# Two graph convolutions: constants in a PSUM bank, five pre-activation banks, and another order of work

## The chip, the cores and the metric

One core of a Trainium2 chip runs the whole program. The metric is the device time in microseconds (us) of one execution, and lower is better. The engines named below are TensorE (PE in the profile; PEld is its weight load), VectorE (DVE), ScalarE (ACT), GpSimd (POOL) and SyncE (SP). Each runs its own list of instructions in order and waits on semaphores.

## The reference, cut to what matters

The model is a graph network on 6,250 nodes and 206,250 edges, with 128 features. It runs `mesh_conv` twice, then an attention layer and a second attention network. The change touches the two `mesh_conv` calls alone:

```
def group_norm(x, gamma, beta, num_groups=G, eps=1e-05):
    xr = x.reshape(n, num_groups, c // num_groups)
    mu = xr.mean(-1, keepdims=True)
    var = ((xr - mu) ** 2).mean(-1, keepdims=True)
    xn = (xr - mu) * jax.lax.rsqrt(var + eps)
    return xn.reshape(n, c) * gamma + beta

def mesh_conv(x, src, dst, ea, w1, b1, g, bt, w2, b2):
    m = jnp.concatenate([x[dst], x[src], ea], axis=-1) @ w1 + b1
    m = jax.nn.silu(group_norm(m, g, bt))
    m = m @ w2 + b2
    out = jax.ops.segment_sum(m, dst, num_segments=n)
    return out / jnp.clip(cnt, 1.0)[:, None]
```

Edges are sorted by destination. Eight groups of 16 features are normalized for each edge.

## The kernel before, in words

`conv_edges` is run once for each convolution. It walks the edges in 101 batches of 2,048; a batch is four quads (k = 0 to 3), and a quad is four tiles of 128 edges, that is one 128x512 tile. In what follows b is the batch being finished, `nxt` the one after it, and `after` the one after that. All five engines run the same loop over batches, each with its own list:

- **GpSimd** fetches the source rows: four indirect DMAs per quad into `gath` (L533), twelve quads deep. It waits only for the pre-activation that last read the slot.
- **SyncE** loads `win` (the destination window), `places`, `cols` and `ea`.
- **TensorE** has two jobs. `pre_activation(b, k)` fills one PSUM bank `z` from the edge attributes (L551), from four products of one-hot matrices with `win` (L555), and from the gathered rows (L558); it then raises `z_ready`. `sum_up(b, k)` multiplies the messages `m` with the one-hot matrix `hot` into `sums` (L567), once ScalarE has raised `m_ready`.
- **ScalarE** squares `z` (`square`, L597), applies Silu to `u` and so makes `m` (L614), and copies the sums into the accumulator `acc` (`copies`, L605 and L607, eight instructions per quad).
- **VectorE** makes the one-hot matrices (`one_hot_T` L643, `one_hot` L682), sums the squares (`variance` L650), finds the inverse standard deviation of a whole batch by Newton steps (`inverse_std`, L664 to L676, on 128x128 tiles), and for each quad does `normalize` (L691, reads `z`), `scale` (L698, gamma) and `shift` (L703, beta, raises `u_ready`).

The order is written out by hand, in one function `step(b, nxt, after)` for each engine. VectorE's list finishes batch b while it takes the variances of `nxt`: `variance(nxt, 3)` stands between `normalize(b, 3)` and `scale(b, 3)`, and the Newton steps of `nxt` follow, mixed with `shift(b, 3)` and three one-hots, ahead of `normalize(nxt, 0)`. TensorE does three pre-activations of `nxt` in a row, then `sum_up(b, 0)`, then a pre-activation of `after`, then the three other sums. ScalarE does Silu of a quad first and then a square:

```
for k in range(BQ):
    g = b.quad(k)
    done(act, u_ready, g + 1)
    act.activation(m[:, k, :], u[:, k % 2, :], ACT.Silu).then_inc(m_ready, 1)
    if nxt and k + 1 < BQ:
        square(nxt, k + 1)
    elif after:
        square(after, 0)
    if k > 0:
        copies(b, k - 1, starts)
```

PSUM has eight banks here: six `z` and two `sums`. A pre-activation waits until `normalize` has read the same bank six quads earlier.

Of the kernel before, what the change touches and what calls it, by code (L numbers as in the profile page):

```python
# [11 lines left out]
P = 128  # L12
# [13 lines left out]
QT = 4  # L26
TB = 16
BQ = TB // QT
# [440 lines left out]
def conv_edges(nc, l, w, C, D, acc):  # L469
# [3 lines left out]
    gamma, beta = row(C, f"c{l}_g"), row(C, f"c{l}_bt")  # L473
    GQ, PQ = RB * BQ, 6
    WQ = GQ
    ZQ, SQ, RC = 6, 2, 2 * RB
    with Stage(nc, f"conv{l}") as st:
        cols = st.sb("cols", [P, RC, 2 * TB])
        gath = st.sb("gath", [P, GQ, QT, P])
# [4 lines left out]
        hotT = st.sb("hotT", [P, PQ, QE])  # L484
        hot = st.sb("hot", [P, BQ, QT, P])
        sq = st.sb("sq", [P, 2, QE])
        var, tmp = st.sb("var", [P, TB * H0]), st.sb("tmp", [P, TB * H0])
        rstd = st.sb("rstd", [P, RB, TB * H0])
        u = st.sb("u", [P, 2, QE])
        m = st.sb("m", [P, BQ, QE])  # L490
        z = [st.ps(f"z{n}", [P, QE]) for n in range(ZQ)]
        sums = [st.ps(f"sums{n}", [P, QE]) for n in range(SQ)]

        meta_landed = [st.sem(f"meta_landed{c}") for c in range(RB)]
        gath_landed = [st.sem(f"gath_landed{n}") for n in range(GQ)]
# [5 lines left out]
        sq_ready, m_ready, placed = (st.sem(n) for n in ("sq_ready", "m_ready", "placed"))  # L501
        cleared = st.sem("cleared")
        zeroed = st.sem("zeroed")
        META = 3 * 16
        NEWTON = 12
        block = st.ctx.enter_context(nc.Block())

        @block.sync
# [30 lines left out]
        @block.tensor  # L539
        def _(pe):  # L540
            pe.sem_inc(z_ready, HEAD)
            pe.sem_inc(sums_ready, HEAD)
            pe.wait_ge(zeroed, 2)

            def pre_activation(b, k):
                s6, s12 = (b.c * BQ + k) % PQ, b.c * BQ + k
                zb = z[s12 % ZQ]
                if k == 1 or b.quad(k) < ZQ:
                    done(pe, hotT_ready, b.quad(k) + 1)
                done(pe, normed, b.quad(k) - ZQ + 1)  # L550
                nc.tensor.matmul(zb[:, :], ea[:, b.c, :], wblock[:, k * QT:(k + 1) * QT, :].rearrange("p t f -> p (t f)"),  # L551
                                 start=True, stop=False, skip_group_check=True)
                pe.wait_ge(win_landed[s12], (b.q + 1) * QT * 16)
                for t in range(QT):
                    nc.tensor.matmul(zb[:, t * P:(t + 1) * P], hotT[:, s6, t * P:(t + 1) * P], win[:, s12, t, :],  # L555
                                     start=False, stop=False, skip_group_check=True)
                pe.wait_ge(gath_landed[s12], (b.q + 1) * QT * 16)
                mm = nc.tensor.matmul(zb[:, :], C["ident"][:, :], gath[:, s12, :, :].rearrange("p t f -> p (t f)"),  # L558
                                      start=False, stop=True, skip_group_check=True)
                mm.then_inc(z_ready, 1)  # L560

            def sum_up(b, k):
                so, g = k % SQ, b.quad(k)
                done(pe, m_ready, g + 1)
                done(pe, placed, 2 * (g - SQ + 1) * QT)
                for t in range(QT):
                    mm = nc.tensor.matmul(sums[so][:, t * P:(t + 1) * P], m[:, k, t * P:(t + 1) * P], hot[:, k, t, :],  # L567
                                          start=True, stop=True)
                mm.then_inc(sums_ready, 1)

            def step(b, nxt, after):

                if nxt:
                    pre_activation(nxt, 1)
                    pre_activation(nxt, 2)
                    pre_activation(nxt, 3)
                sum_up(b, 0)
                if after:
                    pre_activation(after, 0)
                sum_up(b, 1)  # L580
                sum_up(b, 2)
                sum_up(b, 3)
            for k in range(BQ):
                pre_activation(Batch(0, 0), k)
            pre_activation(Batch(0, 1), 0)
            run_batches(pe, step)

        @block.scalar
        def _(act):
            for s in (sq_ready, m_ready, placed):  # L590
                act.sem_inc(s, HEAD)

            def square(b, k):
                g, s2 = b.quad(k), k % 2
                done(act, z_ready, g + 1)
                done(act, var_ready, g - 2 + 1)
                act.activation(sq[:, s2, :], z[(b.c * BQ + k) % ZQ][:, :], ACT.Square, scale=D0 ** -0.5).then_inc(sq_ready, 1)  # L597

            def copies(b, k, starts):
                g, so = b.quad(k), k % SQ  # L600
                done(act, sums_ready, g + 1)
                for t in range(QT):
                    n0 = starts[k * QT + t]
                    done(act, placed, 2 * (g * QT + t))
                    act.activation(acc[:, bass.ds(n0, 1)], sums[so][:, t * P:t * P + 1], ACT.Identity,  # L605
                                   bias=acc[:, bass.ds(n0, 1)]).then_inc(placed, 1)
                    act.copy(acc[:, bass.ds(n0 + 1, P - 1)], sums[so][:, t * P + 1:(t + 1) * P]).then_inc(placed, 1)  # L607

            def step(b, nxt, after):
                starts = starts_of(nc, C, ACT_ENGINE, b)  # L610
                for k in range(BQ):
                    g = b.quad(k)
                    done(act, u_ready, g + 1)
                    act.activation(m[:, k, :], u[:, k % 2, :], ACT.Silu).then_inc(m_ready, 1)  # L614
                    if nxt and k + 1 < BQ:
                        square(nxt, k + 1)
                    elif after:
                        square(after, 0)
                    if k > 0:
                        copies(b, k - 1, starts)  # L620
                copies(b, BQ - 1, starts)
            act.wait_ge(cleared, 1)
            for k in range(BQ):
                square(Batch(0, 0), k)
            square(Batch(0, 1), 0)
            run_batches(act, step)

        @block.vector
        def _(dve):
            for s in (hotT_ready, hot_ready, var_ready, normed, scaled, u_ready, newton):  # L630
                dve.sem_inc(s, HEAD)
            nc.vector.memset(ea[:, :, :], 0.0).then_inc(zeroed, 1)
            nc.vector.tensor_tensor(wblock[:, :, :], bc(C["wrep"][:, (l - 1) * P:l * P].unsqueeze(1), [P, TB, P]),
                                    bc(C["own"][:, :].unsqueeze(2), [P, TB, P]), ALU.mult).then_inc(zeroed, 1)
            nc.vector.memset(acc[:, :], 0.0).then_inc(cleared, 1)

            def one_hot_T(b, k):

# [15 lines left out]
            def inverse_std(b, first_link, last_link):  # L654
# [5 lines left out]
                for n in range(first_link, last_link):  # L660
                    if n == 0:
                        done(dve, var_ready, b.quad(BQ))
                        done(dve, normed, (b.i - RB + 1) * BQ)
                        ins = nc.vector.tensor_scalar(var[:, :], var[:, :], EPS, None, ALU.add)  # L664
                    else:
                        done(dve, newton, b.i * NEWTON + n)
                        if n == 1:
                            ins = nc.vector.tensor_scalar(yi, xi, 1, None, ALU.logical_shift_right)
                        elif n == 2:
                            ins = nc.vector.tensor_scalar(yi, yi, -1.0, MAGIC, ALU.mult, ALU.add)  # L670
                        elif n % 3 == 0:
                            ins = nc.vector.tensor_tensor(tmp[:, :], y, y, ALU.mult)
                        elif n % 3 == 1:
                            ins = nc.vector.scalar_tensor_tensor(tmp[:, :], tmp[:, :], -0.5, var[:, :], ALU.mult, ALU.mult)
                        else:
                            ins = nc.vector.scalar_tensor_tensor(y, tmp[:, :], 1.5, y, ALU.add, ALU.mult)  # L676
                    ins.then_inc(newton, 1)

            def one_hot(b, k):

                done(dve, sums_ready, b.quad(k) - BQ + 1)
                nc.vector.tensor_tensor(hot[:, k, :, :], bc(C["iota_row"][:, :].unsqueeze(1), [P, QT, P]),  # L682
                                        bc(cols[:, b.i % RC, k * QT:(k + 1) * QT].unsqueeze(2), [P, QT, P]), ALU.is_equal)\
                  .then_inc(hot_ready, 1)

            def normalize(b, k):
                done(dve, m_ready, b.quad(k) - 2 + 1)
                if k == 0:
                    done(dve, newton, (b.i + 1) * NEWTON)
                r = rstd[:, b.c, k * QT * H0:(k + 1) * QT * H0].unsqueeze(2)  # L690
                nc.vector.tensor_tensor(u[:, k % 2, :].rearrange("p (g w) -> p g w", w=D0),  # L691
                                        z[(b.c * BQ + k) % ZQ][:, :].rearrange("p (g w) -> p g w", w=D0),
                                        bc(r, [P, QT * H0, D0]), ALU.mult).then_inc(normed, 1)

            def scale(b, k):
                done(dve, normed, b.quad(k) + 1)
                ut = u[:, k % 2, :].rearrange("p (t f) -> p t f", f=P)
                nc.vector.tensor_tensor(ut, ut, bc(gamma.unsqueeze(1), [P, QT, P]), ALU.mult).then_inc(scaled, 1)  # L698

            def shift(b, k):  # L700
                done(dve, scaled, b.quad(k) + 1)
                ut = u[:, k % 2, :].rearrange("p (t f) -> p t f", f=P)
                nc.vector.tensor_tensor(ut, ut, bc(beta.unsqueeze(1), [P, QT, P]), ALU.add).then_inc(u_ready, 1)  # L703

            def step(b, nxt, after):

# [1220 lines left out]
```

## Time and profile before

| what | value |
|---|---|
| median of 3 runs | 9498.83 us (9497.66 to 9503.5) |
| the profiled execution's own time | 9485.96 us |
| its span, first to last instruction | 9484.3 us |
| mean granted TensorE clock | 0.893 of full |
| POOL busy | 6545.8 us (69%) |
| PE busy | 7248.4 us (76%) |
| DVE busy | 6653.2 us (70%) |
| ACT busy | 4194.0 us (44%) |

Busy time is an average over stages of different kinds. The first convolution's gathers run from 199 us to 2363 us after the start, and the second's from 2514 us to 4670 us; the rest of the span belongs to the other layers, which the change doesn't touch. A DMA that GpSimd issues counts as its instruction in the views of engines, since its descriptors are made there.

### The profile page before, as it was taken

The page shows a single profiled execution, that of the slowest core. Times are in us where ns is not written, and L with a number is a line of the kernel's source. Part 1 is how long each engine was busy: PE and PEld are TensorE (multiplying, and loading weights), DVE is VectorE, ACT ScalarE, POOL GpSimd, SP SyncE. Part 2 cuts the span into 40 slices and gives each one's busy share as a digit, 9 for nine tenths or more (in the row PEclk, how much of TensorE's full clock was granted, in tenths as well). Part 3 has the DMA queues.
Part 4 walks back from the last instruction along what each step waited for, and adds up shares of the span by engine and source line. Part 5 has one row for each costly group of instructions (what it writes and reads, how often), then busy time and mean ns, then how long its engine had stood idle before and what let it go on. Part 6 is the DMA issues. An engine that isn't in the chain of part 4 may idle for free. (4 is left out here: it accounts for less than half of the span.)

```text
span 9484.3 us, 177103 instructions
## 1 busy us (share of the span) xinstructions
PE 7248.4 (76%) x44314; PEld 5824.4 (61%) x44314; DVE 6653.2 (70%) x13926; ACT 4194.0 (44%) x19386; POOL 6545.8 (69%) x6618
## 2 busy tenths in 40 slices
PE   2777777777577777777657777777746999999994
PEld 2555555555455555555546666666635999999993
DVE  5778777777677778878776666666665555555556
ACT  0455555555355555555413333333322555555552
POOL 5777777777377777777537777777704777777770
PEclk7999999999798999999879888898866999999996
DMA  5444444443344444444356666666624666666663
GB/s 138 132 126 126 126 126 126 127 127 108 88 128 126 127 127 128 126 126 126 87 163 193 192 192 190 191 194 192 190 72 107 146 145 145 145 145 146 145 146 90
DMA packets 1667933, 1322.98 MB, mean 139 GB/s; under 512 B 578730, under 2 KB 1444339, under 8 KB 1666782
## 3 DMA queue, kind: packets, MB, share of 16 engines
q1 hardware_dynamic: 1427212, 770.46, 29.6%
q0 software_dynamic: 237088, 539.87, 21.9%
q8 instruction: 360, 5.90, 0.3%
q14 instruction: 663, 5.43, 0.2%
q10 hardware_dynamic: 2610, 1.32, 0.1%
HBM read 1250.67 MB, written 60.09 MB: 138 GB/s over the span
## 5 line engine op out<-in xcount | busy, mean ns | idle before, releaser
L533 POOL DMA_INDIRECT conv_gath<-b,plan x3232 | 3336.0, 1032 | 1148.7 <-issue 979.9
L900 POOL DMA_INDIRECT gat_gath<-g,idx x1616 | 1541.0, 954 | 738.6 <-issue 491.8
L900 POOL DMA_INDIRECT attn_gath<-kv,plan x1616 | 1542.1, 954 | 677.2 <-issue 482.7
L605 ACT ACTIVATE acc<-conv_sums,acc 128x1 f32 x3232 | 847.2, 262 | 1727.3 <-PE conv_sums L567 1359.7
L558 PE MATMUL conv_z<-conv_gath,ident 128*128 128x512 f32 x1616 | 917.1, 651 | 632.5 <-DMA conv_gath<-b,plan 631.3
L567 PEld LDWEIGHTS conv_sums<-conv_hot,conv_m 128*128 128x128 f32 x6464 | 956.2, 224 | 621.2 <-ACT conv_m L614 403.8
L567 PE MATMUL conv_sums<-conv_hot,conv_m 128*128 128x128 f32 x6464 | 1005.1, 313 | 359.8 <-ACT conv_m L614 359.8
L555 PEld LDWEIGHTS conv_z<-conv_win,conv_hotT 128*128 128x128 f32 x6464 | 925.1, 206 | 457.2 <-issue 457.2
L650 DVE TENSOR_REDUCE conv_var<-conv_sq 128x32 f32<-128x512 f32 x808 | 549.6, 680 | 775.1 <-ACT conv_sq L597 775.0
L1029 ACT COPY small<-attn_smalls 40x127 f32 x1616 | 417.6, 258 | 1311.5 <-PE attn_smalls L973 1273.2
L551 PE MATMUL conv_z<-conv_wblock,conv_ea 128*128 128x512 f32 x1616 | 938.8, 666 | 34.2 <-DVE conv_hotT L643 33.3
L555 PE MATMUL conv_z<-conv_win,conv_hotT 128*128 128x128 f32 x6464 | 911.8, 287 | 0.0
L607 ACT COPY acc<-conv_sums 128x127 f32 x3232 | 838.5, 259 | 5.5
L921 PE MATMUL gat_p_edge<-weta,plan 128*128 128x136 f32 x3232 | 729.4, 313 | 34.2 <-DMA plan<-in_xeT 18.5
L959 PE MATMUL attn_sums<-attn_hot,attn_val 128*128 128x128 f32 x3232 | 526.4, 314 | 257.8 <-DVE attn_val L1176 252.9
L1107 DVE TENSOR_TENSOR attn_prod<-attn_p_q,attn_gath 128x512 f32<-128x512 f32 x404 | 279.0, 691 | 619.4 <-DMA attn_gath<-kv,plan 520.6
L1010 ACT COPY gat_edge<-gat_p_edge 128x272 f32<-128x272 f32 x808 | 323.1, 400 | 837.1 <-PE gat_p_edge L923 680.6
L558 PEld LDWEIGHTS conv_z<-conv_gath,ident 128*128 128x128 f32 x1616 | 253.9, 198 | 706.1 <-DMA conv_gath<-b,plan 705.6
L614 ACT ACTIVATE conv_m<-conv_u 128x512 f32<-128x512 f32 x808 | 514.0, 636 | 366.1 <-DVE conv_u L703 231.7
L959 PEld LDWEIGHTS attn_sums<-attn_hot,attn_val 128*128 128x128 f32 x3232 | 460.4, 220 | 312.7 <-DVE attn_val L1176 309.8
L682 DVE TENSOR_TENSOR conv_hot<-iota_row,conv_cols 128x512 f32<-128x512 bf16 x808 | 550.8, 682 | 47.3 <-PE conv_sums L567 47.0
L703 DVE TENSOR_TENSOR conv_u<-conv_u,rows 128x512 f32<-128x512 f32 x808 | 557.6, 690 | 21.0
(361 smaller groups left out, 15443.7 us busy)
## 6 DMA issues: line engine op xcount, KB each, us to landing
conv_win<-a SPq DMA_DIRECT2D x3232, 64.0 KB
conv_places<-places SPq DMA_DIRECT2D x202, 512.0 KB
attn_win<-q SPq DMA_DIRECT2D x1616, 64.0 KB
plan<-in_xeT SPq DMA_DIRECT2D x404, 256.0 KB
conv_gath<-b,plan POOLq DMA_INDIRECT x3232
attn_places<-places SPq DMA_DIRECT2D x101, 512.0 KB
plan<-places SPq DMA_DIRECT2D x404, 128.0 KB
attn_gath<-kv,plan POOLq DMA_INDIRECT x1616
```

What stands on the lines that cost most here:

```text
L533: pool.indirect_dma_start(gath[:, b.c * BQ + k, t, :], None, b_table, bass.IndirectOffsetOnAxis(ap=C["src"][:, b.quad(k) * QT + t:b.quad(k ...
L551: nc.tensor.matmul(zb[:, :], ea[:, b.c, :], wblock[:, k * QT:(k + 1) * QT, :].rearrange("p t f -> p (t f)"), start=True, stop=False, skip_ ...
L555: nc.tensor.matmul(zb[:, t * P:(t + 1) * P], hotT[:, s6, t * P:(t + 1) * P], win[:, s12, t, :], start=False, stop=False, skip_group_check= ...
L558: mm = nc.tensor.matmul(zb[:, :], C["ident"][:, :], gath[:, s12, :, :].rearrange("p t f -> p (t f)"), start=False, stop=True, skip_group_c ...
L567: mm = nc.tensor.matmul(sums[so][:, t * P:(t + 1) * P], m[:, k, t * P:(t + 1) * P], hot[:, k, t, :], start=True, stop=True)
L605: act.activation(acc[:, bass.ds(n0, 1)], sums[so][:, t * P:t * P + 1], ACT.Identity, bias=acc[:, bass.ds(n0, 1)]).then_inc(placed, 1)
L607: act.copy(acc[:, bass.ds(n0 + 1, P - 1)], sums[so][:, t * P + 1:(t + 1) * P]).then_inc(placed, 1)
L682: nc.vector.tensor_tensor(hot[:, k, :, :], bc(C["iota_row"][:, :].unsqueeze(1), [P, QT, P]), bc(cols[:, b.i % RC, k * QT:(k + 1) * QT].uns ...
L703: nc.vector.tensor_tensor(ut, ut, bc(beta.unsqueeze(1), [P, QT, P]), ALU.add).then_inc(u_ready, 1)
L900: pool.indirect_dma_start(gath[:, b.c * BQ + k, t, :], None, table, bass.IndirectOffsetOnAxis(ap=rows, axis=0))\
L921: nc.tensor.matmul(et, xeT[:, s4, e], C["weta"][:, :], start=True, stop=False, skip_group_check=True)
L959: mm = nc.tensor.matmul(sums[so][:, t * P:(t + 1) * P], val[:, s2, t, :], hot[:, s2, t, :], start=True, stop=True)
```

## The change

Four things are edited in `conv_edges`. VectorE copies gamma, beta and the row of node numbers into one PSUM bank `p_vec`, in which a Newton scratch tile `tmp` also lies; `scale`, `shift` and `one_hot` read their second input there. That bank is taken from `z`, which has five left, and the bank is picked by the quad's number. The Newton iteration becomes ten instructions in place of twelve. And the order of TensorE and ScalarE is written anew: each quad of `nxt` comes just ahead of the same quad of b.

```
-    ZQ, SQ, RC = 6, 2, 2 * RB
+    ZQ, SQ, RC = 5, 2, 2 * RB
...
+        p_vec = st.ps("p_vec", [P, 512])
+        gammas, betas, iota, tmp = (p_vec[:, n * P:(n + 1) * P] for n in range(4))
...
-        NEWTON = 12
+        NEWTON = 10
...
             def pre_activation(b, k):
-                zb = z[s12 % ZQ]
-                if k == 1 or b.quad(k) < ZQ:
-                    done(pe, hotT_ready, b.quad(k) + 1)
+                zb = z[b.quad(k) % ZQ]
+                done(pe, hotT_ready, b.quad(k) + 1)
                 done(pe, normed, b.quad(k) - ZQ + 1)
...
             def step(b, nxt, after):
-                if nxt:
-                    pre_activation(nxt, 1)
-                    pre_activation(nxt, 2)
-                    pre_activation(nxt, 3)
-                sum_up(b, 0)
-                if after:
-                    pre_activation(after, 0)
-                sum_up(b, 1)
-                sum_up(b, 2)
-                sum_up(b, 3)
+                for k in range(BQ):
+                    if nxt:
+                        pre_activation(nxt, k)
+                    sum_up(b, k)
...
         def _(act):
                 for k in range(BQ):
                     g = b.quad(k)
+                    if nxt:
+                        square(nxt, k)
                     done(act, u_ready, g + 1)
                     act.activation(m[:, k, :], u[:, k % 2, :], ACT.Silu).then_inc(m_ready, 1)
-                    if nxt and k + 1 < BQ:
-                        square(nxt, k + 1)
-                    elif after:
-                        square(after, 0)
                     if k > 0:
                         copies(b, k - 1, starts)
...
         def _(dve):
+            nc.vector.tensor_copy(gammas, gamma).then_inc(constants, 1)
+            nc.vector.tensor_copy(betas, beta).then_inc(constants, 1)
+            nc.vector.tensor_copy(iota, C["iota_row"][:, :]).then_inc(constants, 1)
             nc.vector.memset(acc[:, :], 0.0).then_inc(cleared, 1)
+            dve.wait_ge(constants, 3)
...
-                        elif n % 3 == 0:
-                            ins = nc.vector.tensor_tensor(tmp[:, :], y, y, ALU.mult)
-                        elif n % 3 == 1:
-                            ins = nc.vector.scalar_tensor_tensor(tmp[:, :], tmp[:, :], -0.5, var[:, :], ALU.mult, ALU.mult)
+                        elif n in (3, 7):
+                            ins = nc.vector.tensor_tensor(tmp, y, y, ALU.mult)
+                        elif n == 4:
+                            ins = nc.vector.tensor_tensor(ratio[:, :], tmp, var[:, :], ALU.mult)
+                        elif n == 5:
+                            ins = nc.vector.scalar_tensor_tensor(tmp, ratio[:, :], -10.0 / 3.0, ratio[:, :], ALU.add, ALU.mult)
+                        elif n == 6:
+                            ins = nc.vector.scalar_tensor_tensor(y, tmp, 5.0, y, ALU.add, ALU.mult)
+                        elif n == 8:
+                            ins = nc.vector.scalar_tensor_tensor(tmp, tmp, -0.5 * 0.375 ** 3, var[:, :], ALU.mult, ALU.mult)
                         else:
-                            ins = nc.vector.scalar_tensor_tensor(y, tmp[:, :], 1.5, y, ALU.add, ALU.mult)
+                            ins = nc.vector.scalar_tensor_tensor(y, tmp, 1.5 * 0.375, y, ALU.add, ALU.mult)
...
-                nc.vector.tensor_tensor(hot[:, k, :, :], bc(C["iota_row"][:, :].unsqueeze(1), [P, QT, P]),
+                nc.vector.tensor_tensor(hot[:, k, :, :], bc(iota.unsqueeze(1), [P, QT, P]),
...
-                nc.vector.tensor_tensor(ut, ut, bc(gamma.unsqueeze(1), [P, QT, P]), ALU.mult).then_inc(scaled, 1)
+                nc.vector.tensor_tensor(ut, ut, bc(gammas.unsqueeze(1), [P, QT, P]), ALU.mult).then_inc(scaled, 1)
...
-                nc.vector.tensor_tensor(ut, ut, bc(beta.unsqueeze(1), [P, QT, P]), ALU.add).then_inc(u_ready, 1)
+                nc.vector.tensor_tensor(ut, ut, bc(betas.unsqueeze(1), [P, QT, P]), ALU.add).then_inc(u_ready, 1)
```

VectorE's own `step` is not edited, so the order of its work is the same but for the two Newton steps.

The first place is TensorE's list in the middle of the first convolution, before. A `z` row group of three is one pre-activation, and a `sums` row is one `sum_up`:

```order
L551 MATMUL conv1_z4<-conv1_wblock,conv1_ea 128x512
L555 MATMUL conv1_z4<-conv1_win,conv1_hotT 128x128 x4
L558 MATMUL conv1_z4<-conv1_gath,ident 128x512
L551 MATMUL conv1_z5<-conv1_wblock,conv1_ea 128x512
L555 MATMUL conv1_z5<-conv1_win,conv1_hotT 128x128 x4
L558 MATMUL conv1_z5<-conv1_gath,ident 128x512
L567 MATMUL conv1_sums0<-conv1_hot,conv1_m 128x128 x4
L551 MATMUL conv1_z0<-conv1_wblock,conv1_ea 128x512
L555 MATMUL conv1_z0<-conv1_win,conv1_hotT 128x128 x4
L558 MATMUL conv1_z0<-conv1_gath,ident 128x512
L567 MATMUL conv1_sums1<-conv1_hot,conv1_m 128x128 x4
L567 MATMUL conv1_sums0<-conv1_hot,conv1_m 128x128 x4
```

The same place of TensorE's list in the changed kernel, whose line numbers are three higher:

```order
L554 MATMUL conv1_z0<-conv1_wblock,conv1_ea 128x512
L558 MATMUL conv1_z0<-conv1_win,conv1_hotT 128x128 x4
L561 MATMUL conv1_z0<-conv1_gath,ident 128x512
L570 MATMUL conv1_sums0<-conv1_hot,conv1_m 128x128 x4
L554 MATMUL conv1_z1<-conv1_wblock,conv1_ea 128x512
L558 MATMUL conv1_z1<-conv1_win,conv1_hotT 128x128 x4
L561 MATMUL conv1_z1<-conv1_gath,ident 128x512
L570 MATMUL conv1_sums1<-conv1_hot,conv1_m 128x128 x4
L554 MATMUL conv1_z2<-conv1_wblock,conv1_ea 128x512
L558 MATMUL conv1_z2<-conv1_win,conv1_hotT 128x128 x4
L561 MATMUL conv1_z2<-conv1_gath,ident 128x512
L570 MATMUL conv1_sums0<-conv1_hot,conv1_m 128x128 x4
```

Sums and pre-activations now alternate: every pre-activation but the first of a batch has a sum of the batch before it right ahead of it.

The second place is the start of a batch in ScalarE's list, before (an ISA row is a register load or the like for the copy that follows it):

```order
L614 ACTIVATE conv1_m<-conv1_u 128x512
L597 ACTIVATE conv1_sq<-conv1_z3 128x512
L614 ACTIVATE conv1_m<-conv1_u 128x512
L597 ACTIVATE conv1_sq<-conv1_z4 128x512
L605 ISA
L605 ACTIVATE acc1<-conv1_sums0,acc1 128x1
```

The same place in the changed kernel:

```order
L593 ACTIVATE conv1_sq<-conv1_z3 128x512
L612 ACTIVATE conv1_m<-conv1_u 128x512
L593 ACTIVATE conv1_sq<-conv1_z4 128x512
L612 ACTIVATE conv1_m<-conv1_u 128x512
L601 ISA
L601 ACTIVATE acc1<-conv1_sums0,acc1 128x1
```

The square of a quad of the next batch has moved from behind a Silu to ahead of the Silu of the same quad number.

## Rows read from the trace of the kernel before

**Rows 1.** Waits, 400 to 1900 us (70 batches): waiter <- waited for: us, times, longest.
```profile
POOL conv_gath L533 <- issue: 341.0, 1119, 0.3
DVE conv_var L650 <- ACT conv_sq L597: 262.9, 71, 4.6
```

**Rows 2.** Groups of instructions, first convolution (199 to 2363 us): busy, mean ns | idle ahead.
```profile
L533 POOL DMA_INDIRECT conv_gath<-b,plan x1616 | 1671.9, 1035 | 505.6 <-issue 489.8 <-DVEq L631 13.3 <-PE conv_z L558 2.4
...
L605 ACT ACTIVATE acc<-conv_sums,acc 128x1 f32 x1584 | 415.2, 262 | 856.8 <-PE conv_sums L567 676.9 <-ACT acc L607 21.1 <-issue 8.1
...
L682 DVE TENSOR_TENSOR conv_hot<-iota_row,conv_cols 128x512 f32<-128x512 bf16 x400 | 272.7, 682 | 23.0 <-PE conv_sums L567 22.8
L691 DVE TENSOR_TENSOR conv_u<-conv_z,conv_rstd 128x512 f32<-128x512 f32 x398 | 270.3, 679 | 0.1
...
L664 DVE TENSOR_SCALAR conv_var<-conv_var 128x128 f32<-128x128 f32 x100 | 22.2, 222 | 0.0
```

**Rows 3.** Timeline, 1010.5 to 1014.8 us: start, us, engine and operation.
```profile
1010.71 0.68 DVE L650 TENSOR_REDUCE conv_var<-conv_sq 128x32 f32<-128x512 f32 x1
...
1011.78 0.67 DVE L691 TENSOR_TENSOR conv_u<-conv_z,conv_rstd 128x512 f32<-128x512 f32 x1
1011.91 0.94 POOL L533 DMA_INDIRECT conv_gath<-b,plan  x1 [0.30 <-issue]
...
1012.98 0.68 DVE L698 TENSOR_TENSOR conv_u<-conv_u,rows 128x512 f32<-128x512 f32 x1
1013.16 1.31 POOL L533 DMA_INDIRECT conv_gath<-b,plan  x1 [0.30 <-issue]
...
1013.69 0.69 DVE L703 TENSOR_TENSOR conv_u<-conv_u,rows 128x512 f32<-128x512 f32 x1
```

**Rows 4.** Timeline, the end of a batch on VectorE, 1000 to 1011 us.
```profile
1000.66 0.60 ACT L597 ACTIVATE conv_sq<-conv_z 128x512 f32<-128x512 f32 x1
...
1001.29 0.69 DVE L650 TENSOR_REDUCE conv_var<-conv_sq 128x32 f32<-128x512 f32 x1 [3.91 <-ACT conv_sq L597]
...
1002.63 0.68 DVE L703 TENSOR_TENSOR conv_u<-conv_u,rows 128x512 f32<-128x512 f32 x1
...
1006.93 0.29 DVE L672 TENSOR_TENSOR conv_tmp<-conv_rstd 128x128 f32<-128x128 f32 x1
...
1007.58 0.29 DVE L676 SCALAR_TENSOR_TENSOR conv_rstd<-conv_tmp,conv_rstd 128x128 f32<-128x128 f32 x1
...
1010.10 0.69 DVE L703 TENSOR_TENSOR conv_u<-conv_u,rows 128x512 f32<-128x512 f32 x1
```

**Rows 5.** Timeline, TensorE and ScalarE, 1029 to 1042 us.
```profile
1029.27 0.64 ACT L614 ACTIVATE conv_m<-conv_u 128x512 f32<-128x512 f32 x1
...
1029.80 0.60 ACT L597 ACTIVATE conv_sq<-conv_z 128x512 f32<-128x512 f32 x1
...
1029.97 1.62 PE L567 MATMUL conv_sums<-conv_hot,conv_m 128*128 128x128 f32 x8 [1.87 <-ACT conv_m L614]
...
1031.38 1.92 PE L551 MATMUL conv_z<-conv_wblock,conv_ea 128*128 128x512 f32 x2
...
1035.24 1.02 PE L551 MATMUL conv_z<-conv_wblock,conv_ea 128*128 128x512 f32 x2
...
1036.10 1.05 PE L555 MATMUL conv_z<-conv_win,conv_hotT 128*128 128x128 f32 x8
...
1036.99 1.02 PE L558 MATMUL conv_z<-conv_gath,ident 128*128 128x512 f32 x2
...
1038.05 0.60 ACT L597 ACTIVATE conv_sq<-conv_z 128x512 f32<-128x512 f32 x1 [0.46 <-PE conv_z L558]
...
1040.46 1.05 PE L567 MATMUL conv_sums<-conv_hot,conv_m 128*128 128x128 f32 x8
...
1041.35 1.02 PE L551 MATMUL conv_z<-conv_wblock,conv_ea 128*128 128x512 f32 x2
```

**Rows 6.** Windows, one stretch: us; PE, PEld, DVE, ACT, POOL busy; PEclk, DMA share, GB/s.
```profile
1030.50:1033.91 3.41, 3.41 (x12) 2.38 (x11) 3.38 (x7) 2.59 (x14) 2.80 (x3) 0.50 0.29 82
```

More of the change, by code:

```diff
@@ L486, in conv_edges @@
         sq = st.sb("sq", [P, 2, QE])
-        var, tmp = st.sb("var", [P, TB * H0]), st.sb("tmp", [P, TB * H0])
+        var, ratio = st.sb("var", [P, TB * H0]), st.sb("ratio", [P, TB * H0])
         rstd = st.sb("rstd", [P, RB, TB * H0])
@@ L503, in conv_edges @@
         zeroed = st.sem("zeroed")
+        constants = st.sem("constants")
         META = 3 * 16
-        NEWTON = 12
+        NEWTON = 10
         block = st.ctx.enter_context(nc.Block())
@@ L571, in step @@
             def step(b, nxt, after):
-                if nxt:
-                    pre_activation(nxt, 1)
-                    pre_activation(nxt, 2)
-                    pre_activation(nxt, 3)
-                sum_up(b, 0)
-                if after:
-                    pre_activation(after, 0)
-                sum_up(b, 1)
-                sum_up(b, 2)
-                sum_up(b, 3)
+                for k in range(BQ):
+                    if nxt:
+                        pre_activation(nxt, k)
+                    sum_up(b, k)
             for k in range(BQ):
                 pre_activation(Batch(0, 0), k)
-            pre_activation(Batch(0, 1), 0)
             run_batches(pe, step)
@@ L596, in square @@
                 done(act, var_ready, g - 2 + 1)
-                act.activation(sq[:, s2, :], z[(b.c * BQ + k) % ZQ][:, :], ACT.Square, scale=D0 ** -0.5).then_inc(sq_ready, 1)
+                act.activation(sq[:, s2, :], z[b.quad(k) % ZQ][:, :], ACT.Square, scale=D0 ** -0.5).then_inc(sq_ready, 1)
             def copies(b, k, starts):
@@ L624, in _ @@
                 square(Batch(0, 0), k)
-            square(Batch(0, 1), 0)
             run_batches(act, step)
@@ L691, in normalize @@
                 nc.vector.tensor_tensor(u[:, k % 2, :].rearrange("p (g w) -> p g w", w=D0),
-                                        z[(b.c * BQ + k) % ZQ][:, :].rearrange("p (g w) -> p g w", w=D0),
+                                        z[b.quad(k) % ZQ][:, :].rearrange("p (g w) -> p g w", w=D0),
                                         bc(r, [P, QT * H0, D0]), ALU.mult).then_inc(normed, 1)
```

## Prediction, made before the changed kernel was run

> **What bounds the kernel now.** I read the page first: GpSimd is busy for 69% of the span, and in the table of engines no engine looks full. So the question is what GpSimd waits for. In the waits over 70 batches of the first convolution, its idle time ahead of a gather stands under "issue", 0.3 us each time, and it waits for nothing else that counts [rows 1]. The groups say the same for the whole convolution: 1616 gathers of 1.035 us with 489.8 / 1616 = 0.303 us between them, and 2.4 us in all spent on a pre-activation bank [rows 2]. GpSimd therefore runs back to back and sets the pace: 16 x 1.338 = 21.4 us per batch. The others follow. VectorE waits 262.9 / 70 = 3.8 us per batch for a square [rows 1]; that is slack which exists because the gathers are slow, and the number to keep in mind for what a new order may use up.
>
> The gathers are themselves stretched. In the timeline the shortest takes 0.94 us: the one at 1011.91 ran beside VectorE's `normalize` (L691), which reads one operand in PSUM and one in SBUF. The next took 1.31 us; it began 0.18 us into a `scale` (L698), which has two SBUF inputs [rows 3]. This is what the constants' bank aims at: the mean of 1.035 us has 0.095 us of such stretch in it, at most 3232 x 0.095 = 307 us in both convolutions. The Trainium skill has the rule behind it (SBUF — State Buffer, Who interferes with whom): a VectorE instruction with two SBUF inputs contends with a GpSimd instruction that reads SBUF, one with at most one SBUF input does not. The two gathers just named agree; by the rule alone the kernel would come out faster, which is the first rival below.
>
> **The change part by part: the order.** I expect the gathers to stop being the bound, since the new lists of TensorE and ScalarE close a loop that the old ones left open. ScalarE now does `square(nxt, k)` and only then Silu of (b, k). The square needs `pre_activation(nxt, k)`, which stands behind `sum_up(b, k-1)` in TensorE's list, which needs Silu of (b, k-1). So from one Silu to the next everything is in series. Step by step, at the full clock, as starts [rows 5]:
>
> - Silu to the sum that waits for it: 1029.27 to 1029.97, 0.70.
> - Sum to the next L551: 1040.46 to 1041.35, 0.89.
> - L551 to L555: 1035.24 to 1036.10, 0.86.
> - L555 to L558: 1036.10 to 1036.99, 0.89.
> - L558 to the square that waits for it: 1036.99 to 1038.05, 1.06.
> - Square to the next Silu: I take the 0.53 by which ScalarE spaces a Silu and a square, 1029.27 to 1029.80.
>
> From Silu to square it is 4.40, and 4.93 to the next Silu. Before, three pre-activations ran ahead of the first sum, so a sum and the squares were not linked quad by quad.
>
> **The batch's end** is longer. Silu of (nxt, 0) needs the Newton steps of `nxt`, and these need `variance(nxt, 3)` and so the last square. From that square to the variance it is 1000.66 to 1001.29, 0.63. From the variance to the start of `shift(nxt, 0)` it is 1001.29 to 1010.10, 8.81, and the shift takes 0.69 [rows 4]. Two of the small Newton instructions go: 1006.93 to 1007.58 is two of them, 0.65. So 8.81 + 0.69 - 0.65 = 8.85, and 0.04 to the Silu, the gap between the L558 that ends at 1038.01 and its square [rows 5]. Square to Silu across the batch's end: 0.63 + 8.85 + 0.04 = 9.52 us.
>
> **Sum.** A batch is three passes from Silu to square, two from square to Silu, and the end: 3 x 4.40 + 2 x 0.53 + 9.52 = 23.8 us. That is 2.4 us more than 21.4, and 100 intervals in each of two convolutions make 200 x 2.37 = 474 us. On the profiled execution's own 9486 us this gives 9960; the median of the runs shown is 13 us higher, so 9970 for a median.
>
> **What this hides.** Faster gathers are then worth nothing: at 0.94 + 0.303 us a batch's sixteen take 19.9 us, and GpSimd would wait near 4 us per batch for `z_ready`. They would be worth something again if the loop came below 21.4 us. The ring of five banks costs nothing in this order: `pre_activation(nxt, k+1)` needs `normalize(b, k)`, which lies ahead of the Silu and the sum it is already queued behind. VectorE's own way through a quad is the next to be late: variance to the end of the next quad's shift, 1010.71 to 1014.38, is 3.67 [rows 3], with 0.63 and 0.04 it is 4.34 against 4.93. At the batch's end ScalarE is nearly late: Silu of (b, 3) starts about 0.63 + 2.02 + 0.04 = 2.7 us after the last square (the shift at 1002.63 ends at 1003.31, 2.02 after the variance [rows 4]), then come sixteen copies of 0.26 [rows 2], and TensorE needs 0.70 + 0.89 + 0.86 + 0.89 + 1.02 = 4.4 for the next z; both end near 7.1, ahead of 9.52. The wait for `hotT_ready` at every quad asks for a one-hot made a quad or more earlier. The three constant copies stand once in each convolution's start; at a few tenths of a microsecond each they make about 1 us, which I leave out.
>
> **PSUM operands.** Before, no VectorE instruction of the convolutions writes PSUM. The nearest row, L691, reads PSUM and takes 679 ns against 682 for L682 from SBUF [rows 2], so I take no change. The seven small Newton instructions that touch `tmp` are the less certain ones, as they wait on each other: from 0.29 [rows 4] down to the 0.22 of L664 [rows 2], or as much up, is 7 x 0.07 = 0.5 us per batch either way, 100 us in all. The Trainium skill speaks against the bank here (VectorE: DVE Perf Modes, The TRN2 errata — SBUF-src ops pay a fixed extra latency per instruction): it puts 120 fixed cycles on a PSUM source and 58 on SBUF, an estimated 0.065 us; over the fourteen such instructions between the variance and the shift that would add 0.9 us per batch and make it about 10150. L691 against L682 doesn't show it.
>
> **The rivals.** First, *the loop is hidden and the gathers still bind*. It has the 3.8 us of VectorE's slack for it. Gathers between 1.243 and 1.338 us, part of the stretch left by the Newton steps with two SBUF inputs and by the one-source operations: I take 20.2 us per batch, 240 us less, 9260 as a median. It decides once a batch's chain is under 21.4 us, that is if the end of 9.52 were 7.1 or less, or each quad 0.8 shorter. The steps above are all forced by order or data, so I see no place where that would come from.
>
> Second, *the clock makes it worse*. TensorE's granted clock was 0.50, the 1.2 GHz level, from 1030.50 to 1033.91 [rows 6]; ahead of it the sum at 1029.97 had waited 1.87 us, and an L551 inside it took 1.92 in place of 1.02 [rows 5]. In the new order TensorE idles about 3.4 us before `sum_up(b, 3)`. A slow stretch that follows falls on that sum and on the first pre-activation of `after`, which with 1.7 us more end near 8.8 and are still just covered by 9.52: I charge nothing. If it falls on `sum_up(nxt, 0)` and what follows, all of 3.41 / 2 = 1.7 us is on the path: 25.5 us per batch, 340 us more, 10310.
>
> Third, *the change doesn't do what it says*: the gathers stay at 1.035 us. Then the loop, not they, still sets 23.8 us, and the time is the forecast's.
>
> **How the numbers follow.** The forecast has 0.65 and the third rival, which gives the same time, 0.12: together 0.77 at 9970, by itself 9850 to 10090, the 0.5 us either way and some hundredths per hand-over. The clock has 0.12 and ends at 10310. The gathers' rival has 0.09 with 9260. About 0.02 is left for a chain that lands by chance at today's pace. The range of 9850 to 10310 takes in the forecast and the clock and leaves out some 2 in 10. About 0.2% is what a measurement of this kernel can tell from no change, 19 us; slower by more has 0.77 + 0.12 = 0.89, faster 0.09, the same 0.02.
>
> **What the profile would show.** Right: a batch every 23.8 us; gathers near 0.95 to 1.0 us with GpSimd waiting on `z_ready` for some 3 to 4 us per batch; each L558 followed by a square that waited for it, and each sum waiting for its Silu, four times a batch; VectorE waiting for squares about 7 us per batch, since its own work takes 21.4 - 3.8 - 0.65 = 17 of the 23.8. Wrong: GpSimd still back to back, or squares that find their `z` ready. It would also be wrong if the end of a batch, variance to shift, is far from 8.85 us, or if slow stretches of the clock come more often than once a batch and lie on the sums.

## The result, and the profile after

The changed kernel takes 10000.35 us (median of 4 runs, 9998.43 to 10006.08) against 9501.17 for the kernel before on the same chip: a ratio of 1.0529, 95% interval 1.0515 to 1.0542. It is slower by 499 us; forecast were 9970 us, and 474 us from the longer batches. The profiled execution has a span of 9997.8 us and a mean granted clock of 0.904.

Waits of the changed kernel, 400 to 1900 us, which hold 62.5 batches (250 sums, four a batch; us in total, times, longest):

```profile
ACT conv_sq L593 <- PE conv_z L561: 554.5, 245, 5.5
PE conv_sums L570 <- ACT conv_m L612: 460.2, 250, 3.4
DVE conv_var L647 <- ACT conv_sq L593: 448.2, 189, 3.7
POOL conv_gath L537 <- issue: 275.8, 905, 0.3
POOL conv_gath L537 <- PE conv_z L561: 240.8, 113, 5.2
```

Against [rows 1], GpSimd is no longer back to back: it waits 240.8 / 62.5 = 3.9 us per batch for a pre-activation. The sums wait for a Silu 250 times, four times a batch, and 245 of the 250 squares wait for their `z`. VectorE waits 448.2 / 62.5 = 7.2 us per batch for squares, where it was 3.8.

Groups of the changed kernel, 199 to 2600 us (busy, mean ns, idle ahead), which answer to [rows 2]:

```profile
L537 POOL DMA_INDIRECT conv_gath<-b,plan x1616 | 1561.3, 966 | 809.8 <-issue 441.0 <-PE conv_z L561 354.1 <-DVEq L624 14.6
...
L706 DVE TENSOR_TENSOR conv_u<-conv_u,conv_p_vec 128x512 f32<-128x512 f32 x395 | 270.7, 685 | 10.2
L694 DVE TENSOR_TENSOR conv_u<-conv_z,conv_rstd 128x512 f32<-128x512 f32 x396 | 270.3, 683 | 0.1
L685 DVE TENSOR_TENSOR conv_hot<-conv_p_vec,conv_cols 128x512 f32<-128x512 f32 x396 | 270.0, 682 | 0.0
L701 DVE TENSOR_TENSOR conv_u<-conv_u,conv_p_vec 128x512 f32<-128x512 f32 x395 | 268.5, 680 | 3.4
...
L673 DVE SCALAR_TENSOR_TENSOR conv_p_vec<-conv_ratio 128x128 f32<-128x128 f32 x99 | 29.7, 300 | 3.4
```

The bank of constants did what it says: a gather takes 0.966 us in place of 1.035, and the instructions that read it take 680 to 685 ns, no more than before. The gathers still have 26 ns of stretch on the 940 of the shortest. The gain does not reach the time, since GpSimd now waits for others.

Timeline of the changed kernel, one batch from its second square on (start, us, engine and operation):

```profile
1007.13 0.60 ACT L593 ACTIVATE conv_sq<-conv_z 128x512 f32<-128x512 f32 x1 [3.86 <-PE conv_z L561]
...
1007.62 0.62 ACT L612 ACTIVATE conv_m<-conv_u 128x512 f32<-128x512 f32 x1
...
1008.29 1.16 PE L570 MATMUL conv_sums<-conv_hot,conv_m 128*128 128x128 f32 x8 [1.21 <-ACT conv_m L612]
...
1009.29 1.02 PE L554 MATMUL conv_z<-conv_wblock,conv_ea 128*128 128x512 f32 x2
...
1010.15 1.05 PE L558 MATMUL conv_z<-conv_win,conv_hotT 128*128 128x128 f32 x8
...
1011.04 1.02 PE L561 MATMUL conv_z<-conv_gath,ident 128*128 128x512 f32 x2
...
1012.10 0.60 ACT L593 ACTIVATE conv_sq<-conv_z 128x512 f32<-128x512 f32 x1 [1.92 <-PE conv_z L561]
...
1012.60 0.62 ACT L612 ACTIVATE conv_m<-conv_u 128x512 f32<-128x512 f32 x1
...
1017.08 0.60 ACT L593 ACTIVATE conv_sq<-conv_z 128x512 f32<-128x512 f32 x1 [1.92 <-PE conv_z L561]
...
1017.71 0.69 DVE L647 TENSOR_REDUCE conv_var<-conv_sq 128x32 f32<-128x512 f32 x1 [3.69 <-ACT conv_sq L593]
...
1020.44 2.07 PE L570 MATMUL conv_sums<-conv_hot,conv_m 128*128 128x128 f32 x8 [3.40 <-ACT conv_m L612]
...
1022.30 1.82 PE L554 MATMUL conv_z<-conv_wblock,conv_ea 128*128 128x512 f32 x2
...
1025.86 0.69 DVE L706 TENSOR_TENSOR conv_u<-conv_u,conv_p_vec 128x512 f32<-128x512 f32 x1
1025.91 0.60 ACT L593 ACTIVATE conv_sq<-conv_z 128x512 f32<-128x512 f32 x1 [1.22 <-PE conv_z L561]
...
1026.58 0.63 ACT L612 ACTIVATE conv_m<-conv_u 128x512 f32<-128x512 f32 x1
...
1031.07 0.60 ACT L593 ACTIVATE conv_sq<-conv_z 128x512 f32<-128x512 f32 x1 [3.86 <-PE conv_z L561]
```

The loop is there to be read: square 1007.13, Silu 1007.62, sum 1008.29, the three parts of the next pre-activation, square 1012.10, Silu 1012.60, and the next square 4.98 us after the last at 1017.08. The batch's end follows: variance 1017.71, shift of the next batch at 1025.86, its Silu at 1026.58, 9.50 us after the last square. From one batch's second square to the next's it is 1031.07 - 1007.13 = 23.94 us. The sum at 1020.44 and the L554 at 1022.30 are slow: after 3.40 us of waiting the granted clock is 0.50, the 1.2 GHz level, from 1020.60 to 1023.90. They still end in time for the square at 1025.91, just ahead of the Silu that VectorE lets start at 1026.58.

This batch is typical. `inverse_std` starts once per batch with L661, and of the 200 distances from one L661 to the next, 100 in each convolution, 188 are 23.94 to 23.96 us; six are 25.1 to 25.8 us, and the mean is 23.99.

### The profile page after: what moved, and what is told of

It reads as the page before. It is cut to its first block and busy times, and to the rows that moved or that the text cites. A ratio compares the mean times of both kernels' runs of the same rounds, so it can differ in the third digit from the quotient of the medians.

```text
span 9997.8 us, 177307 instructions
## 1 busy us (share of the span) xinstructions
PE 7250.4 (73%) x44314; PEld 5670.8 (57%) x44314; DVE 6545.1 (65%) x13528; ACT 4224.3 (42%) x19386; POOL 6333.4 (63%) x6618
## 5 line engine op out<-in xcount | busy, mean ns | idle before, releaser
L537 POOL DMA_INDIRECT conv_gath<-b,plan x3232 | 3121.4, 966 | 1814.9 <-issue 882.1
L570 PE MATMUL conv_sums<-conv_hot,conv_m 128*128 128x128 f32 x6464 | 1032.3, 308 | 1493.1 <-ACT conv_m L612 1491.9
L570 PEld LDWEIGHTS conv_sums<-conv_hot,conv_m 128*128 128x128 f32 x6464 | 863.7, 208 | 2166.1 <-ACT conv_m L612 2164.0
L593 ACT ACTIVATE conv_sq<-conv_z 128x512 f32<-128x512 f32 x808 | 482.4, 597 | 1863.0 <-PE conv_z L561 1847.3
L558 PEld LDWEIGHTS conv_z<-conv_win,conv_hotT 128*128 128x128 f32 x6464 | 945.8, 210 | 471.8 <-issue 471.8
L554 PE MATMUL conv_z<-conv_wblock,conv_ea 128*128 128x512 f32 x1616 | 965.2, 684 | 34.4 <-DVE conv_hotT L640 34.4
L558 PE MATMUL conv_z<-conv_win,conv_hotT 128*128 128x128 f32 x6464 | 928.7, 291 | 0.0
L561 PE MATMUL conv_z<-conv_gath,ident 128*128 128x512 f32 x1616 | 843.3, 604 | 6.4 <-DMA conv_gath<-b,plan 6.4
L706 DVE TENSOR_TENSOR conv_u<-conv_u,conv_p_vec 128x512 f32<-128x512 f32 x808 | 553.7, 685 | 21.0
L701 DVE TENSOR_TENSOR conv_u<-conv_u,conv_p_vec 128x512 f32<-128x512 f32 x808 | 549.3, 680 | 7.1
```

What stands on the lines that cost most here:

```text
L537: pool.indirect_dma_start(gath[:, b.c * BQ + k, t, :], None, b_table, bass.IndirectOffsetOnAxis(ap=C["src"][:, b.quad(k) * QT + t:b.quad(k ...
L706: nc.vector.tensor_tensor(ut, ut, bc(betas.unsqueeze(1), [P, QT, P]), ALU.add).then_inc(u_ready, 1)
```

## The experiments

Three theories were put against each other: the loop (the new order puts Silu, sum, pre-activation and square in series), the ring (five banks make TensorE wait for a normalize) and the operands (VectorE is slower with PSUM operands).

**One pre-activation ahead of each sum.** The changed kernel, with TensorE's list alone edited:

```
-                for k in range(BQ):
-                    if nxt:
-                        pre_activation(nxt, k)
+                if nxt:
+                    pre_activation(nxt, 0)
+                for k in range(BQ):
+                    if nxt and k + 1 < BQ:
+                        pre_activation(nxt, k + 1)
                     sum_up(b, k)
```

> The changed kernel with one difference: TensorE does the pre-activation of the next quad ahead of each sum (0, 1, sum 0, 2, sum 1, 3, sum 2, sum 3). Loop theory (the new order puts Silu, sum, pre-activation and square of each quad in series): the series is cut, the gathers set the pace again at 16 x (0.966 + 0.303) = 20.3 us per batch, 1.1 us below before, so about 9280 us; VectorE's wait for squares falls from about 7 to about 4 us per batch. Ring theory (five banks make TensorE wait for a normalize): still 9900 or more, with waits of L554 for a normalize. Operand theory (VectorE's instructions with PSUM operands are what costs): still about 10000.

Measured: 9249.45 us, ratio 0.9743 (0.9727 to 0.976), 31 us under what the loop theory gave. Its groups and, below them, its waits, both 400 to 1900 us:

```profile
L537 POOL DMA_INDIRECT conv_gath<-b,plan x1187 | 1139.8, 960 | 361.9 <-issue 359.1 <-PE conv_z L561 2.8
...
L669 DVE TENSOR_SCALAR conv_rstd<-conv_rstd 128x128 int32<-128x128 int32 x74 | 28.6, 386 | 0.0
```
```profile
POOL conv_gath L537 <- issue: 359.1, 1178, 0.3
ACT conv_m L614 <- DVE conv_u L708: 280.2, 192, 2.1
DVE conv_var L649 <- ACT conv_sq L595: 254.1, 80, 4.2
```

GpSimd is back to back again, at 16 x (0.960 + 0.303) = 20.2 us per batch, and VectorE's wait is 254.1 / 74 = 3.4 us. All that was changed is where three pre-activations stand in one list, each one sum earlier: that cuts the series, and with it 751 us. The ring and operand theories fall with this run as causes of the slowdown, and the version is faster than both kernels. (On L669 see the last section.)

**The new order alone.** The kernel before, with the new `step` of TensorE and ScalarE; `hotT_ready` is waited for at every quad, as in the changed kernel:

```
-                if nxt:
-                    pre_activation(nxt, 1)
-                    pre_activation(nxt, 2)
-                    pre_activation(nxt, 3)
-                sum_up(b, 0)
...
+                for k in range(BQ):
+                    if nxt:
+                        pre_activation(nxt, k)
+                    sum_up(b, k)
...
+                    if nxt:
+                        square(nxt, k)
                     done(act, u_ready, g + 1)
```

> The kernel before with the new order of TensorE and ScalarE alone: six banks, constants in SBUF, twelve Newton instructions. Loop theory: as the changed kernel, plus two Newton instructions of 0.33 us at the end of a batch, 23.94 + 0.65 = 24.6 us per batch or a little more if the slow clock is no longer covered, so 10130 to 10330 us. Ring and operand theories: about 9500, the time of before, as neither cause is in it.

Measured: 10331.14 us, ratio 1.0882 (1.0863 to 1.09), 1 us over the upper end of what the loop theory gave. Its batches alternate between 24.93 and 26.27 us, from one L653 (the start of `inverse_std` here) to the next. In its timeline, the end of a batch and the first loop behind it in the long kind, and, from 1023.93 on, the end of a batch in the short kind:

```profile
997.65 0.60 ACT L589 ACTIVATE conv_sq<-conv_z 128x512 f32<-128x512 f32 x1 [1.91 <-PE conv_z L557]
...
1007.83 0.63 ACT L608 ACTIVATE conv_m<-conv_u 128x512 f32<-128x512 f32 x1 [0.73 <-DVE conv_u L692]
...
1008.51 1.42 PE L566 MATMUL conv_sums<-conv_hot,conv_m 128*128 128x128 f32 x8 [2.05 <-ACT conv_m L608]
...
1009.72 1.91 PE L550 MATMUL conv_z<-conv_wblock,conv_ea 128*128 128x512 f32 x2
...
1013.98 0.60 ACT L589 ACTIVATE conv_sq<-conv_z 128x512 f32<-128x512 f32 x1 [5.52 <-PE conv_z L557]
...
1023.93 0.60 ACT L589 ACTIVATE conv_sq<-conv_z 128x512 f32<-128x512 f32 x1 [1.92 <-PE conv_z L557]
...
1033.93 0.60 ACT L589 ACTIVATE conv_sq<-conv_z 128x512 f32<-128x512 f32 x1 [2.37 <-PE conv_z L557]
...
1034.42 0.62 ACT L608 ACTIVATE conv_m<-conv_u 128x512 f32<-128x512 f32 x1
```

The order by itself makes the kernel slower. It is slower still than with the rest of the change, by 331 us or 1.6 us per batch. Two Newton instructions more would by themselves be 0.65 of that; the rest is the clock. In the long kind the last square to the next Silu is 1007.83 - 997.65 = 10.18 us in place of 9.50, which is the Newton instructions. Then the first sum of the batch, which waited 2.05 us, and the pre-activation behind it fall into a slow stretch (granted clock 0.50 from 1009.25 to 1012.66), and Silu to square takes 1013.98 - 1007.83 = 6.15 us in place of 4.49. This is the second rival of the prediction, in a kernel where a batch's end is a little longer. In the short kind the clock is at 0.50 from 1026.33 to 1033.15, on the last sum and the pre-activation behind it. The square then comes 10.00 us after the last one, and the Silu behind it at 10.49.

**The order undone.** The changed kernel with TensorE's and ScalarE's old `step`:

```
-                for k in range(BQ):
-                    if nxt:
-                        pre_activation(nxt, k)
-                    sum_up(b, k)
+                if nxt:
+                    pre_activation(nxt, 1)
+                    pre_activation(nxt, 2)
+                    pre_activation(nxt, 3)
+                sum_up(b, 0)
+                if after:
+                    pre_activation(after, 0)
...
-                    if nxt:
-                        square(nxt, k)
...
+                    if nxt and k + 1 < BQ:
+                        square(nxt, k + 1)
+                    elif after:
+                        square(after, 0)
```

> The changed kernel with the old order of TensorE and ScalarE: five banks, constants in PSUM, ten Newton instructions. Loop theory: the slowdown is gone, 20.3 us per batch if the gathers bind (9280 us), up to 21.3 if in this order five banks make the third pre-activation in a row wait for a normalize (9480 us). Ring or operand theory: still about 9950 to 10000.

Measured: 9530.73 us, ratio 1.0039 (1.0025 to 1.0053), 50 us over the upper end of the loop theory's bracket. Its waits, 400 to 1900 us:

```profile
PE conv_z L554 <- DVE conv_u L704: 190.0, 70, 3.1
...
POOL conv_gath L537 <- PE conv_z L561: 82.7, 81, 2.6
```

Most of the slowdown is gone with the order, so the loop theory stands; but the wait that the ring theory names is there in this kernel. Three pre-activations in a row need six banks to go without a wait: with five, TensorE waits once a batch for a normalize, 190.0 / 70 = 2.7 us, and a batch takes 21.6 us on average. The faster gathers are given back whole: GpSimd waits 82.7 / 70 = 1.2 us per batch. The clock has a part in it too: its mean from 400 to 1900 us is 0.84, against 0.91 in the kernel before, and no run here separates that from the wait. So the bank of constants, taken from the ring, did call for some other order; the one it got was the wrong one.

**Silu first.** The changed kernel, with ScalarE's list turned round for three quads of four:

```
-                    if nxt:
+                    if nxt and k + 1 == BQ:
                         square(nxt, k)
                     done(act, u_ready, g + 1)
                     act.activation(m[:, k, :], u[:, k % 2, :], ACT.Silu).then_inc(m_ready, 1)
+                    if nxt and k + 1 < BQ:
+                        square(nxt, k)
```

> The changed kernel with ScalarE's half turned round for three of four quads: Silu of quad k ahead of the square of quad k of the next batch (the last quad keeps its order, since its shift comes behind that variance). Loop theory: only the step from square to Silu leaves the series; Silu to sum to pre-activation to square stays, and VectorE's way from a square's variance to the next shift takes the place of the link that is cut. So a small gain: between 23.3 and 23.9 us per batch, 9870 to 9990 us. If ScalarE's order were the whole of it, the time would fall to that of the run with one pre-activation ahead, about 9250.

Measured: 9847.80 us, ratio 1.0376 (1.0358 to 1.0393), 22 us under the bracket. In its waits ScalarE now waits for VectorE at every quad:

```profile
ACT conv_m L612 <- DVE conv_u L708: 582.9, 258, 3.9
...
DVE conv_var L649 <- ACT conv_sq L593: 404.6, 259, 2.7
```

As was expected, the link that was cut is replaced by the next one, a square's variance and the shift behind it. ScalarE's order alone is not the cause: with it turned round 9847.80 us are left, while TensorE's place for the pre-activation alone brought 9249.45.

**Constants in SBUF, in the changed kernel.**

```
-                nc.vector.tensor_tensor(ut, ut, bc(gammas.unsqueeze(1), [P, QT, P]), ALU.mult).then_inc(scaled, 1)
+                nc.vector.tensor_tensor(ut, ut, bc(gamma.unsqueeze(1), [P, QT, P]), ALU.mult).then_inc(scaled, 1)
...
-                nc.vector.tensor_tensor(ut, ut, bc(betas.unsqueeze(1), [P, QT, P]), ALU.add).then_inc(u_ready, 1)
+                nc.vector.tensor_tensor(ut, ut, bc(beta.unsqueeze(1), [P, QT, P]), ALU.add).then_inc(u_ready, 1)
```

and the same for the node numbers in `one_hot`.

> The changed kernel with gamma, beta and the node numbers read from SBUF again (the Newton scratch stays in PSUM). Loop theory: gathers stretch back to about 1.03 us, 21.4 us per batch, still below the loop's 23.9, so the time stays at 10000 within 20 us. Operand theory: several per cent faster, towards 9500. If the stretched gathers were on the path, it would be slower by up to 200 us.

Measured: 10044.64 us, ratio 1.0578 (1.056 to 1.0595), against 1.0529 for the changed kernel: 44 us slower, where 20 were allowed. Its groups, 400 to 1900 us:

```profile
L537 POOL DMA_INDIRECT conv_gath<-b,plan x1012 | 1042.4, 1030 | 458.7 <-issue 285.2 <-PE conv_z L561 173.5
...
L706 DVE TENSOR_TENSOR conv_u<-conv_u,rows 128x512 f32<-128x512 f32 x247 | 170.9, 692 | 6.4
...
L640 DVE TENSOR_SCALAR conv_hotT<-conv_places,iota_col 128x512 f32<-128x512 bf16 x248 | 127.9, 516 | 0.0
...
L667 DVE TENSOR_SCALAR conv_rstd<-conv_rstd 128x128 int32<-128x128 int32 x62 | 18.5, 298 | 0.0
```

The same groups of the changed kernel:

```profile
L706 DVE TENSOR_TENSOR conv_u<-conv_u,conv_p_vec 128x512 f32<-128x512 f32 x250 | 171.3, 685 | 6.5
...
L640 DVE TENSOR_SCALAR conv_hotT<-conv_places,iota_col 128x512 f32<-128x512 bf16 x251 | 120.0, 478 | 0.0
...
L667 DVE TENSOR_SCALAR conv_rstd<-conv_rstd 128x128 int32<-128x128 int32 x62 | 13.6, 220 | 0.0
```

The operand theory has the wrong sign. The gathers are stretched again, to 1.030 us, and GpSimd still waits for `z` (173.5 us), so they are off the path. What I had left out is VectorE's own side: L667 takes 298 ns in place of 220, each `one_hot_T` 38 ns more, each shift 7 ns more. Between the variance and the next batch's shift stand one L667, two `one_hot_T` and two shifts; by these means that would be 0.078 + 0.076 + 0.014 = 0.17 us per batch, 34 of the 44 us.

The distances between batches say that this is only part of it. Most are 23.97 or 24.03 us, 0.07 us more than in the changed kernel on average, which makes some 14 us. The larger part is that 25 of the 200 are 24.95 to 25.7 us, against six there: 19 more at 1.3 us each, some 24 us. One of the 25:

```profile
1229.48 0.60 ACT L593 ACTIVATE conv_sq<-conv_z 128x512 f32<-128x512 f32 x1 [1.92 <-PE conv_z L561]
...
1239.65 0.60 ACT L593 ACTIVATE conv_sq<-conv_z 128x512 f32<-128x512 f32 x1 [2.54 <-PE conv_z L561]
...
1240.14 0.62 ACT L612 ACTIVATE conv_m<-conv_u 128x512 f32<-128x512 f32 x1
```

The granted clock is 0.50 from 1232.22 to 1239.04, on the last sum and the pre-activation behind it, so the square comes 10.17 us after the last one and holds up the Silu. Why such batches are more frequent in this run stays open.

**Constants in SBUF, one pre-activation ahead.** The same edit in the fastest order.

> The run with one pre-activation ahead, with gamma, beta and the node numbers read from SBUF again. Loop theory: here the gathers set the pace, so their stretch is on the path: 16 x (1.03 + 0.303) = 21.3 to 21.4 us per batch and 9470 to 9500 us, the time of before. If the gain of that run came from its order alone and the bank of constants is worth nothing, it stays at 9250.

Measured: 9531.13 us, ratio 1.004 (1.0026 to 1.0055). Its group of gathers, 400 to 1900 us:

```profile
L537 POOL DMA_INDIRECT conv_gath<-b,plan x1111 | 1162.3, 1046 | 338.9 <-issue 338.9
```

Where the gathers set the pace, the bank is worth 9531 - 9249 = 282 us. The gain of the first run is the bank's, let through by an order that doesn't stand in its way. I had expected up to 9500; the gathers are at 1.046 us here, a little longer than before, and 16 x (1.046 + 0.305) = 21.6 us per batch gives the difference.

**Twelve Newton instructions, one pre-activation ahead.** The Newton loop of before in that order, with `tmp` left in PSUM and `NEWTON = 12`.

> The run with one pre-activation ahead, with the twelve Newton instructions of before (scratch still in PSUM). Loop theory: the end of a batch is no longer on the path where the gathers bind, so the two instructions cost nothing: 9250 within 25 us. If the end of a batch still sets the pace there, 200 x 0.65 us = 130 us more, 9380.

Measured: 9240.07 us, ratio 0.9738 (0.9721 to 0.9754), against 0.9743 with ten instructions. No cost can be told: the end of a batch is off the path where the gathers bind. In the run of the new order alone the same two instructions are on the path in every second batch, by the 10.18 us in place of 9.50 read there.

## Why the prediction was right, and which terms missed

| step (us) | predicted | measured |
|---|---|---|
| Silu to the sum | 0.70 | 0.67 (1007.62 to 1008.29) |
| sum to the next L554 | 0.89 | 1.00 (1008.29 to 1009.29) |
| L554 to L558 | 0.86 | 0.86 |
| L558 to L561 | 0.89 | 0.89 |
| L561 to square | 1.06 | 1.06 |
| square to Silu | 0.53 | 0.50 (1012.10 to 1012.60) |
| last square to first Silu of the next batch | 9.52 | 9.50 (1017.08 to 1026.58) |
| a batch | 23.8 | 23.94 |

- **The bound.** Right: GpSimd set the pace before, and in the changed kernel the loop does. The first run shows it by cutting the loop: there the gathers set the pace again.
- **The loop.** Right in kind. One term was mis-sized: the sum to the next pre-activation, 0.89 from a sum that had its turn without a wait. A sum that waits for its Silu takes 1.16 in the row in place of 1.05, and the next matmul comes 1.00 behind. Silu to square is 4.48 for 4.40, three times a batch; with two squares to Silu 0.03 shorter each and an end 0.02 shorter this makes the batch 0.16 longer, 23.94 for 23.78. 200 x (23.94 - 21.41) = 506, where 499 was measured between the medians, 513.5 between the two profiled executions (9997.8 - 9484.3), and 474 forecast.
- **The batch's end.** Right: variance to the shift's end is 1026.55 - 1017.71 = 8.84, predicted 8.85. The seven small instructions with `tmp` in PSUM came out at 0.28 to 0.30, so the 0.5 us either way was not used. ScalarE's last copy starts at 1024.43 and takes 0.26, so it ends 7.6 us after the last square, where the prediction had 7.1: its sum left out the half microsecond of the Silu ahead of the copies. That too lies under the 9.50.
- **What the loop hides.** The ring: right, no wait of L554 for a normalize stands among the waits of the changed kernel. The old order with five banks has that wait, so this holds for the new order. The gathers: that they are worth nothing was off by 44 us, in part for VectorE's side of the contention.
- **The gathers' rule.** The rule on two SBUF inputs (the Trainium skill, SBUF — State Buffer, Who interferes with whom) agrees with 1.035 against 0.966 us, and with 9531 against 9249 us in the order that lets it through. The 9260 that this rival gave is what the first run took, but the changed kernel could not take it. Two things in the prediction's account of it were not right. It gave that section's other half, on instructions with at most one SBUF input, without its condition: outside the modes that use two ports. In the changed kernel `one_hot_T`, which has one, does stretch gathers (the last section). And it read [rows 3] without the `one_hot` (L682) below: the gather at 1011.91, which took 0.94 us, ran beside an instruction with two SBUF inputs for 0.47 us too. What tells those gathers apart is the instruction that runs when a gather begins. From 300 to 2200 us of the kernel before, the 147 that begin during L682 take 1.312 us on average, the 446 during a `scale` or `shift` 1.089, and those that begin during a `normalize`, a `variance` or nothing 0.944.

```profile
1012.38 0.67 DVE L682 TENSOR_TENSOR conv_hot<-iota_row,conv_cols 128x512 f32<-128x512 bf16 x1
```

- **PSUM operands.** The Trainium skill's fixed cycles (VectorE: DVE Perf Modes, The TRN2 errata — SBUF-src ops pay a fixed extra latency per instruction) would have added 0.9 us per batch by the prediction's estimate. Three of the fourteen instructions counted there (L669 twice and L673) write PSUM and do not read it, so the estimate should have been 0.7. The trace differs from both: `scale` and `shift` with a PSUM operand take 680 and 685 ns, against 685 and 692 in the run with SBUF constants. The measurement decides.
- **The clock.** Charged at nothing, and right for all but six of the 200 batches: the slow stretch falls on the sum at 1020.44 and the pre-activation behind it, and the square at 1025.91 comes 8.83 us after the last one (the prediction had 8.8), still ahead of the Silu at 9.50. In one of the six the clock is at 0.50 from 1307.20 to 1314.02 and the square comes 10.18 us after the last one. Such batches make some 8 us of the 499. How near the clock was to the path shows in the run of the new order alone.

## What to carry to other kernels

When two in-order engines hand quads to each other, follow one item through both lists: if each engine takes the item of the next batch just ahead of the one it already holds, every hand-over lies on one chain, and its steps add up however little each engine is busy. A buffer ring that is cut by one needs an order that asks for one buffer less, and here one step of lead was enough: moving three pre-activations ahead by one sum was worth 751 us. A gain at the bound only counts if the chain beside it stays below the new pace, so work out both before joining them in one change.

## What the runs showed of the hardware that was not expected

- The contention of VectorE and GpSimd works in both directions, and it hangs on when the two meet. With the constants in SBUF, VectorE's one-source instructions take longer: L667 298 ns for 220, `one_hot_T` 516 for 478. But the same instruction takes 386 ns in the run with one pre-activation ahead (L669 there), where the gathers are hardly stretched. From 300 to 2200 us, 88 of its 94 begin 0.5 to 0.7 us after a gather began and take 394 ns on average; in the changed kernel 78 of the 80 begin 0.1 to 0.3 us after one and take 220.
- With the constants in PSUM the gathers keep 0.020 to 0.026 us of stretch over the 0.940 of the shortest. In the changed kernel nearly all of it lies with `one_hot_T`: from 300 to 2200 us, 231 of 1299 gathers begin during one and take 1.066 us on average, the other 1068 take 0.943. No run here took `one_hot_T` out, so this is read from the times alone at which they begin. In the rows below the first gather begins while VectorE is idle and the second 0.25 us into a `one_hot_T`:

```profile
1007.36 0.94 POOL L537 DMA_INDIRECT conv_gath<-b,plan  x1 [0.38 <-PE conv_z L561]
...
1008.36 0.48 DVE L640 TENSOR_SCALAR conv_hotT<-conv_places,iota_col 128x512 f32<-128x512 bf16 x1
...
1008.61 1.05 POOL L537 DMA_INDIRECT conv_gath<-b,plan  x1 [0.30 <-issue]
```

- A group of eight matmuls that had to wait for its first operand (L570) shows 1.16 us and is followed after 1.00 us; without a wait it is 1.05 and 0.89 [rows 5].
